# A conditioned transformer block on eight cores: new orders of the engines in attention, the second norm by tile, weighing by banks, scores over four row groups

**Profiler page.** One profiled execution on the slowest core, in us unless ns is written; L12 is line 12 of the kernel. 1 busy time (PEld: TensorE's weight loads), 2 busy tenths in 40 slices (PEclk: granted clock), 3 DMA queues, 4 the chain that ended last, 5 costly groups with the idle time before them and its releaser, 6 DMA issues.

```text
span 116.4 us, 2379 instructions; the slowest of 8 cores (112.8 to 116.4 us)
## 1 busy us (share of the span) xinstructions
PE 98.1 (84%) x939; PEld 84.4 (72%) x939; DVE 57.8 (50%) x154; ACT 54.1 (46%) x113; POOL 43.7 (38%) x62
## 2 busy tenths in 40 slices
PE   5959899595499999989939939998999869999980
PEld 1326599384389999867829826867999769999970
DVE  5865980454644022234994090208538994454312
ACT  3684610934756239265055239216497020896000
POOL 7525830704504501918710001700488997000000
PEclk9999999999655599999995555569999999999998
DMA  4999999926899994000000000000000001100011
GB/s 93 238 274 304 218 195 323 397 92 156 236 221 198 226 191 99 0 6 0 0 3 6 0 0 0 0 0 0 6 0 0 0 7 49 51 0 0 0 51 51
DMA packets 5118, 10.74 MB, mean 92 GB/s; under 512 B 522, under 2 KB 2738, under 8 KB 5012
## 3 DMA queue, kind: packets, MB, share of 16 engines
q1 hardware_dynamic: 5088, 10.58, 35.4%
q10 hardware_dynamic: 20, 0.02, 0.2%
HBM read 9.97 MB, written 0.63 MB: 91 GB/s over the span
## 4 chain that ended last, share of the span: by engine, by line
PE 54%; DMA 13%; DVE 12%; ACT 10%; issue 4%; SPq 4%; POOL 1%; DVEq 0%; ACTq 0%
DMA raw<-in_w_v 13%; PE ring L756 10%; PE ring L903 9%; PE ring L762 7%; PE score L840 7%; PE pv L861 5%; PE ring L881 4%; PE pt L849 4%; PE ring L810 3%; ACT wfc L326 2%; PE ring L883 2%; DVE probs L533 2%; DVE row_max L526 2%; PE ring L821 1%; DVE h L575 1%
## 5 line engine op out<-in xcount | busy, mean ns | idle before, releaser
L756 PE MATMUL ring<-tok,wfc 128*128 128x256 f32 x126 | 16.2, 285 | 0.5 <-DVE tok L582 0.3
L756 PEld LDWEIGHTS ring<-tok,wfc 128*128 128x128 f32 x126 | 15.5, 188 | 1.1 <-issue 0.5
L762 PE MATMUL ring<-tok,wqk 128*128 128x256 f32 x98 | 15.5, 307 | 0.6 <-issue 0.6
L271 POOL TENSOR_TENSOR wfc<-fc_raw,wfc 128x288 fp32r<-128x288 f32 (+1 forms) x12 | 9.2, 796 | 16.6 <-ACT wfc L326 9.9
L762 PEld LDWEIGHTS ring<-tok,wqk 128*128 128x128 f32 x98 | 13.8, 208 | 1.3 <-issue 1.0
L903 PE MATMUL ring<-wfc,g_hi 128*128 128x288 f32 x72 | 14.6, 297 | 0.0
L271 POOL TENSOR_TENSOR wfc<-raw,wfc 128x288 fp32r<-128x288 f32 x9 | 7.2, 799 | 17.3 <-ACT wfc L326 16.4
L849 PE MATMUL pt<-ident,probs 128*128 128x128 f32 x32 | 7.0, 357 | 7.0 <-ACT probs L356 7.0
L840 PEld LDWEIGHTS score<-qkt 18*64 18x64 f32 x256 | 10.2, 165 | 2.4 <-issue 1.4
L903 PEld LDWEIGHTS ring<-wfc,g_hi 128*128 128x128 f32 x72 | 11.5, 189 | 0.0
L840 PE MATMUL score<-qkt 18*64 18x64 f32 x256 | 11.3, 255 | 0.3 <-ACT qkt L342 0.3
(11 more groups left out here) (125 smaller groups left out, 173.3 us busy)
## 6 DMA issues: line engine op xcount, KB each, us to landing
fc_raw<-in_w_fc SPq DMA_DIRECT2D x3, 576.0 KB, 16.9
ada_space<-in_w_late SPq DMA_DIRECT2D x1, 1296.0 KB, 15.0
raw<-in_w_fc SPq DMA_DIRECT2D x3, 432.0 KB, 6.5
ada_space<-ada_scratch SPq DMA_DIRECT2D x4, 288.0 KB, 11.2
ada_space<-ada_scratch SPq DMA_DIRECT2D x2, 576.0 KB, 11.9
raw<-in_w_qk SPq DMA_DIRECT2D x3, 288.0 KB, 8.2
ada_space<-in_w_early SPq DMA_DIRECT2D x1, 648.0 KB, 7.1
x_sb<-in_x SPq DMA_DIRECT2D x2, 288.0 KB, 5.3
```

Source lines behind the costliest of these rows:

```text
L271: last = pool.tensor_tensor(to[:, part], of[:, part], upper[:, part], ALU.subtract)
L756: return mm(to[0:count, 0:HT], w[:, of_w, channels], tok[:, of_tok, half(g_)], start=k == 0, stop=k == len(PASSES) - 1)
L762: return mm(to[:, kind * HT:(kind + 1) * HT], wqk[:, of_w, at:at + P], tok[:, of_tok, half(g_)], start=start, stop=stop)
```

**Old kernel.**

| | before |
|---|---|
| time, median of 2 runs | 118.97 us (118.9 to 119.04) |
| the profiled execution's own time | 118.21 us |
| its span on the slowest core | 116.4 us |
| spans of the 8 cores | 112.8 to 116.4 us |
| granted clock, median of die 0 | 0.892 |
| TensorE busy | 98.1 us (84%) |
| VectorE, ScalarE, GpSimd busy | 57.8, 54.1, 43.7 us |

**Reference program.**

```python
ada = silu(c) @ W_ada + b_ada
shift_msa, scale_msa, gate_msa, shift_mlp, scale_mlp, gate_mlp = split(ada, 6)
h = layernorm(x) * (1 + scale_msa) + shift_msa
qkv = h @ W_qkv + b_qkv                      # 16 heads of 18 channels
attn = softmax(q k^T * 18 ** -0.5)           # over 64 tokens of one sequence
x = x + gate_msa * ((attn @ v) @ W_proj + b_proj)
h = layernorm(x) * (1 + scale_mlp) + shift_mlp
x = x + gate_mlp * (gelu(h @ W_fc1 + b_fc1) @ W_fc2 + b_fc2)
```

**Change tried.** Its parts:

- Queries and keys of the first half: the last two of the seven passes are made chunk by chunk, so that chunks are ready one after the other, and ScalarE copies them ahead of its work on the value weights. The value weights are loaded before the late conditioning weights.
- The first norm of the second half is modulated, copied and split in one instruction for two blocks of channels instead of one each.
- `scores(p)` makes all 16 heads of a tile in one row, with the four row groups in turn, into both banks; it waits until both banks have been read.
- `weigh_values(p, b)` waits for one bank of transposed probabilities, and each bank of them is freed for itself.
- The second norm is transposed, copied and split for one tile of 128 tokens at a time, in the ring; the outputs of the last tile go through the ring too.
- The inverse roots of tiles 2 and 3 are made one by one, and `down(0)` can be cut in two.
- The lists of TensorE, ScalarE and VectorE through attention are made anew, and GpSimd's at the end of attention.

The diff, cut to these parts:

```diff
-RING_ORDER = ([("qk", 0, c) for c in range(3)] + [("ada",), ("v", 0), ("v", 1), ("qk", 1, 0), ("qk", 1, 1), ("ot", 0)]
-              + [("qk", 1, 2), ("pr", 0), ("qk", 1, 3), ("ot", 1), ("pr", 1), ("v", 2), ("v", 3), ("ot", 2), ("pr", 2)]
-              + [("fc1", 0, c) for c in range(2)] + [("pr", 3)]
-              + [("fc1", 0, c) for c in range(2, FC)] + [("fc2", 0), ("fc2", 1)]
+RING_ORDER = ([("qk", 0, c) for c in range(3)] + [("ada",), ("qk", 1, 0), ("qk", 1, 1), ("v", 0), ("qk", 1, 2), ("v", 1), ("qk", 1, 3)]
+              + [("ot", 0), ("pr", 0), ("ot", 1), ("pr", 1), ("v", 2), ("v", 3), ("ot", 2), ("ln", 0), ("ln", 1), ("pr", 2)]
+              + [("fc1", 0, c) for c in range(2)] + [("ot", 3)] + [("fc1", 0, c) for c in range(2, 5)] + [("pr", 3)]
+              + [("fc1", 0, c) for c in range(5, 8)] + [("ln", 2), ("fc1", 0, 8), ("fc2", 0), ("ln", 3), ("fc2", 1)]
               + [("fc1", 1, c) for c in range(FC)] + [("fc2", 2), ("fc2", 3)])
 LATE_KINDS = LATE // C
...
+            sp.dma_start(v_raw, w_v).then_inc(s_v_ld, 16)
             sp.dma_start(wada_late[0:KADA], w_late).then_inc(s_late, 16)
-            sp.dma_start(v_raw, w_v).then_inc(s_v_ld, 16)
-            sp.dma_start(wproj[:, :, :], w_proj).then_inc(s_proj_ld, 16)
             for n in range(3):
                 sp.dma_start(fc1_raw[:, n, :], w_fc1[:, n, :]).then_inc(s_fc1_ld[n], 16)
+            sp.dma_start(wproj[:, :, :], w_proj).then_inc(s_proj_ld, 16)
...
-            for n in range(FC):
+            def fc2_lo(n):
                 lo(10 + n, wfc2[:, 1, n, :], fc2_raw[:, n, :], wfc2[:, 0, n, :], 10 + n // 3)
-                if n == FC // 3 - 1:
-                    roots(0, 1, 3)
-                elif n == 2 * FC // 3 - 1:
-                    roots(1, 1, 4)
-            for c in range(FC):
+            def g_lower(c):
                 pool.wait_ge(s_g_hi, c + 1)
                 pool.tensor_tensor(g_lo[:, c, :], g32[:, c % 2, :], g_hi[:, c, :], ALU.subtract).then_inc(s_g_lo[0], 1)
-                if c == FC // 2:
-                    roots(TH, TH, 5)
+            pool.wait_ge(s_w_lo, FC1_LO)
+            roots(0, 1, 3)
+            fc2_lo(0)
+            roots(1, 1, 4)
+            for n in range(1, FC):
+                fc2_lo(n)
+            g_lower(0)
+            roots(2, 1, 5)
+            for c in range(1, 6):
+                g_lower(c)
+            roots(3, 1, 6)
+            for c in range(6, FC):
+                g_lower(c)
             pool.wait_ge(s_bfc2, 16)
...
-                act.wait_ge(ready["ht2"], g_ * 2 + 1)
-                nc.scalar.activation(tok[:, A_HI:B_LO:2, half(g_)], score[0][:, :].rearrange("p (n t) -> p n t", n=2),
+            def t2_hi(t):
+                act.wait_ge(ready["ln"], t + 1)
+                of = bank("ln", t)
+                nc.scalar.activation(tok[:, A_HI:B_LO:2, cols(t)], of[:, 0:2 * P].rearrange("p (n t) -> p n t", n=2),
                                      ACT.Copy).then_inc(s_t2_hi, 1)
-                act.wait_ge(ready["ht2"], g_ * 2 + 2)
-                nc.scalar.activation(tok[0:RW, R, half(g_)], score[1][0:RW, 0:HT], ACT.Copy).then_inc(s_t2_hi, 1)
+                nc.scalar.activation(tok[0:RW, R, cols(t)], of[0:RW, 2 * P:3 * P], ACT.Copy).then_inc(s_t2_hi, 1)
             def gelu(g_, c):
                 k = g_ * FC + c
...
                 return a.rearrange("p (h d) -> p h d", d=D)
             hi(s_qk_ld[0], 16, heads[A_HI], by_head(qk_raw[:, 0, :]))
+            t1_hi(0)
             hi(s_qk_ld[1], 16, heads[B_HI], by_head(qk_raw[:, 1, :]))
-            t1_hi(0, 0)
-            t1_hi(0, 1)
+            t1_hi(1)
             hi_rest(s_qk_ld[2], 16, heads[R], by_head(qk_raw[:, 2, :]))
-            t1_hi(0, 2)
+            t1_hi(2)
+            for c in range(HEADS4 // 2):
+                take_qk(0, c)
             hi(s_v_ld, 16, wv[:, A_HI, :], v_raw[:, 0, :])
             hi(s_v_ld, 16, wv[:, B_HI, :], v_raw[:, 1, :])
             hi_rest(s_v_ld, 16, wv[:, R, :], v_raw[:, 2, :])
-            for c in range(HEADS4 // 2):
-                take_qk(0, c)
+            t1_hi_both()
+            t1_hi_second_rest()
             act.wait_ge(ready["ada"], 1)
             nc.scalar.activation(ada_sb[:, :], bank("ada")[:, 0:C], ACT.Copy).then_inc(s_ada_row, 1)
-            t1_hi(1, 0)
-            t1_hi(1, 1)
+            exp(0, 0)
+            fc1_hi(0)
+            take_qk(1, 0)
+            exp(0, 1)
+            fc1_hi(1)
+            take_pt(0, 0)
+            take_qk(1, 1)
             act.wait_ge(s_ones, 2)
-            fc1_hi(0)
-            t1_hi(1, 2)
-            exp(0, 0)
             take_v(0)
-            exp(0, 1)
-            take_pt(0, 0)
+            exp(1, 0)
+            take_pt(0, 1)
+            exp(1, 1)
             take_v(1)
-            take_pt(0, 1)
-            fc1_hi(1)
-            exp(1, 0)
-            exp(1, 1)
+            take_qk(1, 2)
             take_pt(1, 0)
-            take_qk(1, 0)
+            fc1_hi(2)
+            take_qk(1, 3)
             take_pt(1, 1)
-            take_qk(1, 1)
-            fc1_hi(2)
             take_ot(0)
-            take_qk(1, 2)
-            take_qk(1, 3)
             fc2_hi(0)
+            exp(2, 0)
             take_ot(1)
-            exp(2, 0)
-            fc2_hi(1)
+            take_pt(2, 0)
             exp(2, 1)
             take_v(2)
-            take_pt(2, 0)
+            take_pt(2, 1)
+            fc2_hi(1)
+            fc2_hi(2)
             exp(3, 0)
-            take_pt(2, 1)
             take_v(3)
-            exp(3, 1)
-            nc.scalar.activation(table[0:1, 1:2], ident[0:1, 0:1], ACT.Gelu_apprx_tanh)
             take_pt(3, 0)
-            fc2_hi(2)
-            take_pt(3, 1)
             take_ot(2)
             t2_hi(0)
+            exp(3, 1)
+            t2_hi(1)
+            take_pt(3, 1)
+            nc.scalar.activation(table[0:1, 1:2], ident[0:1, 0:1], ACT.Gelu_apprx_tanh)
+            gelu(0, 0)
             take_ot(3)
-            for c in range(FC):
+            for c in range(1, 7):
                 gelu(0, c)
-            t2_hi(1)
+            t2_hi(2)
+            gelu(0, 7)
+            gelu(0, 8)
+            t2_hi(3)
             for c in range(FC):
                 gelu(1, c)
...
+            def modulate_both(op):
+                held = both_blocks().rearrange("p n (q l) -> p n q l", l=L)
+                which = 0 if op is ALU.mult else 2
+                by = mod_t[:, which:which + 2, SH:B].unsqueeze(3).to_broadcast([P, 2, SH, L])
+                if op is ALU.mult:
+                    dve.wait_ge(s_ht1, 3)
+                    v.tensor_tensor(held, held, by, op).then_inc(s_scaled, 1)
+                else:
+                    dve.wait_ge(s_scaled, 4)
+                    v.tensor_tensor(held, held, by, op).then_inc(s_mod, 1)
+            def modulate_second_rest(op):
...
+            def t1_lo_both():
+                dve.wait_ge(s_t1_hi, 4)
+                v.tensor_tensor(tok[:, A_LO:R:2, half(1)], both_blocks(), tok[:, A_HI:B_LO:2, half(1)], ALU.subtract).then_inc(s_t1, 1)
...
-            def t2_lo(g_):
-                dve.wait_ge(s_t2_hi, g_ * 2 + 1)
-                v.tensor_tensor(tok[:, A_LO:R:2, half(g_)], score[0][:, :].rearrange("p (n t) -> p n t", n=2),
-                                tok[:, A_HI:B_LO:2, half(g_)], ALU.subtract).then_inc(s_t2, 1)
-                dve.wait_ge(s_t2_hi, g_ * 2 + 2)
+            def t2_lo(t):
+                of = bank("ln", t)
+                dve.wait_ge(s_t2_hi, 2 * t + 2)
+                v.tensor_tensor(tok[:, A_LO:R:2, cols(t)], of[:, 0:2 * P].rearrange("p (n t) -> p n t", n=2),
+                                tok[:, A_HI:B_LO:2, cols(t)], ALU.subtract).then_inc(s_t2, 1)
                 rows = slice(REM, 2 * REM)
-                v.tensor_tensor(tok[rows, R, half(g_)], score[1][rows, 0:HT], tok[rows, R, half(g_)],
-                                ALU.subtract).then_inc(s_t2, 1)
+                v.tensor_tensor(tok[rows, R, cols(t)], of[rows, 2 * P:3 * P], tok[rows, R, cols(t)], ALU.subtract).then_inc(s_t2, 1)
...
             dve.wait_ge(s_mod_tr, 2)
             v.tensor_copy(mod_r[:, :, :], ring[2][0:RW, 0:2 * GAP].rearrange("p (g s) -> p g s", g=2)[:, :, 0:B]).then_inc(s_mod_t, 1)
             dve.wait_ge(s_mod_t, 2)
-            modulate(0, 0, ALU.mult)
-            modulate(0, 1, ALU.mult)
-            modulate(0, 0, ALU.add)
-            modulate(0, 1, ALU.add)
-            t1_lo(0, 0)
-            modulate(0, 2, ALU.mult)
-            t1_lo(0, 1)
-            modulate(0, 2, ALU.add)
-            t1_lo(0, 2)
+            modulate(0, ALU.mult)
+            modulate(1, ALU.mult)
+            modulate(0, ALU.add)
+            modulate(1, ALU.add)
+            modulate(2, ALU.mult)
+            t1_lo(0)
+            modulate(2, ALU.add)
             k = root(TH, TH, 2, k)
+            t1_lo(1)
+            t1_lo(2)
             normalise(2)
             normalise(3)
-            modulate(1, 0, ALU.mult)
```

(233 more changed lines are left out.)

54 lines of the change are left out of this document (31 added, 23 removed).

**Forecast.** From 22 to 78 us TensorE was taken as the bound, slowed by waits and a falling clock. Terms of 1.5 + 4.5 + 2 + 2 = 10 us took 118.97 to 109.0 us, between 104.5 and 115.0.

**Effect.** The kernel now needs 12.1% less time.

The kernel after takes 104.95 us (median of 11 runs, 104.0 to 107.67) against 119.37 us for the kernel before in the same calls (10 runs). The ratio is 0.8794, with a 95% interval from 0.8748 to 0.884: 14.4 us are gone. In some executions the cores of a die show a lower clock and the kernel is slower: times here are medians of all executions, ratios leave the slower ones out and so differ a little from the quotients of the medians, and four profiles (before with its waits filled, after with the old order, with the old start and with two row groups) are of slower executions.

A forecast was written before the change was run, and what follows sets the result against it.

The forecast's parts named there:

- the four terms of the sum: From 22 to 78 us: earlier start 1.5, shorter waits for exponentials 4.5, faster scores 2 and clock 2 us; sum 10 us.
- The clock gives back 2 us: TensorE's clock before the MLP: a full clock would give back 4.2 and 4.6 us; 2 us taken.
- both falls: TensorE's clock falls after half-busy stretches: 14 us at 0.70 and 12 us at 0.53, priced at 4.2 and 4.6 us.
- The early start is worth 1.5 of 2.5 us: First scores start some 2.5 us earlier, with late conditioning behind them; 1.5 us counted, since part meets the wait for exponentials.
- The waits for exponentials shrink by 4.5 of 7.0 us: TensorE's three waits in attention: earlier first maximum, queries, keys and second tile's scores before the first transpose save 4.5 us.
- Scores over four row groups gain 2 us: Eight score rows, some 11 us, bound by the array: four row groups could halve them or do nothing; 2 us taken.
- The MLP doesn't change: Behind 78 us the MLP is nearly all TensorE and does not change.
- The way to 122 us: Finer second norm makes engines wait around last tile's softmax and first MLP products: about 122 us; slower by over 2% 0.06.

**Why the range held, and which steps were mis-sized.**

The forecast was 109.0 us (104.5 to 115.0), faster with a chance of 0.83. The measured time is 104.95 us, ratio 0.8794: the direction and the range held, and the gain was 14.4 us where 10 had been summed. The range held by 0.45 us at its lower end, and each of the four terms of the sum was too small, two of them by far.

The main cause: attention and the stretch ahead of it got shorter by 9.3 us at the full clock, and by another 5.1 us because TensorE is idle less in these stretches (busy for 7.82 of 8 us where it was 3.06 of 6 us, on the slowest cores), and its clock falls for a shorter time. Both come from one square of four kernels. With useless products in TensorE's waits the kernel before took 0.941 of its time, the kernel after took 0.879, and the kernel after with its own waits filled 0.863. So 0.941 - 0.863 of 119.37 us is the change at the full clock, and the rest of the 14.4 us is the clock's. Each share is uncertain by about 1.5 us. Of the part at the full clock, about a third lies ahead of the first score (10.9 us to 7.5 us in the two filled kernels); the rest, 3.1 us up to the last tile's scores and 2.5 us from there to the MLP, is a sum of shorter score rows (up to 3.0 us), shorter waits and the finer second norm, which were not all separated.

- "The clock gives back 2 us." This is the step that failed most. The forecast read rightly that each fall followed a stretch in which TensorE was busy for half of the time, and priced both falls at 4.2 and 4.6 us, but it held that most of the second would remain and then took 2 us, less than the first fall alone, for which it gave no reason. The square gives 5.1 us. Filling the waits shortened the stretch from the first score to the last tile's by 3.5 us before and by 0.3 us after, and the one from there to the MLP by 4.7 and 1.9 us: the first fall gave back nearly all of its price and the second more than half. On the slowest cores the 14 us at 0.70 are gone, but 8 us at 0.78 stand behind a gap of 2.3 us; at the last tile some 18 us at 0.51 to 0.53 became 7 us at 0.63. Four other cores kept a short fall at 25 us (0.79 from 24 to 32 us). The Trainium skill, "TensorE: Matmul & The Clock Gate", Part 1, says that "the default state is throttled, and activity releases the throttle". The traces agree: with 29 products that compute nothing, five of the eight cores of the kernel before stood at 1.00 through attention, and the kernel took 7.1 us less.
- "The early start is worth 1.5 of 2.5 us." Mis-sized. From the first product of queries and keys to the first score took 10.6 us before and 7.5 us after, 3.1 us less. Before, ScalarE waited 5.4 us for the load of the value weights and copied queries and keys only behind its work on them. With the old order of copies and loads alone put back, the kernel after took 107.89 us, 0.917 of before; the first score came 2.1 us later and the median span rose by 2.7 us. The other 1.0 us fits the late conditioning, moved behind the first scores, which was not tried alone. No later wait met the early start, against the forecast's discount of 1 us.
- "The waits for exponentials shrink by 4.5 of 7.0 us." The size was right, they fell by 4.9 us to 2.1 us. Half of the mechanism was wrong. The forecast had the products of queries and keys and the second tile's scores fill the gap. With those put back behind the first transposes, and the late conditioning (1.7 us) left behind the first scores, the kernel took 105.57 us, ratio 0.873, no slower than the kernel after at 0.879. Moved ahead, the queries and keys also brought a new wait of 1.6 us for their tokens, which the forecast didn't have. By the traces, what closed the gap is the other half: VectorE takes the first maximum early and modulates two blocks in one instruction, so the first exponential starts 3.2 us after the first score and not 6.2 us. The late conditioning, now behind the scores, fills part of what is left. VectorE's order was not tried alone, and neither were the orders around the second half's waits.
- "Scores over four row groups gain 2 us." Too little, though of the right kind. A tile's row fell from 1.91 to 1.16 us at the full clock, 3.0 us for four tiles; the scores alone, put into the kernel before, took 4.1 us off it, where some of the rows ran at the low clock and all rows together fell from 11.3 to 6.3 us. With two row groups in place of four, the kernel after took about 1.5 us more by the medians, with no interval.
- "The MLP doesn't change." Held: 37.6 us before, 37.1 us after.
- The way to 122 us, in which a finer second norm makes the engines wait on each other around the last tile: it did not come. A wait of 1.4 us for the norm's rows stands there, where one of 1.7 us stood before, and beside it a new one of 0.7 us for the third tile's outputs. The norm by tile and the weighing by banks were not tried alone, so what they bring of the 2.5 us that the last tile's stretch lost with all waits filled (17.2 to 14.7 us) stays open.

**What to carry to other kernels.**

Where the granted clock falls behind half-idle stretches, price it first, with useless products in the waits: one such run tells at least what the clock costs, and a second one on the changed kernel tells how much of the gain is the clock's and how much is the change's. Look at every core, as one unfilled wait can let the clock of the slowest core fall all the same. A wait of the busy engine can be closed by moving the engines that feed it, and not only by finding other work for it; here the feeding chain lost 3.0 us. Look at how long that chain is before reordering the products. A saving ahead of the first dependent stage carried to the end in full here; discount it only for a later wait that can be named.

**What the runs showed of the hardware.**

- Score products of 18x64 by 64, float32: 64 instructions took 1.91 us with two groups of rows writing one bank at a time, and 1.16 us with four groups in turn over two banks, both at a granted 1.00. At half clock the same were 3.32 and 1.98 us. The Trainium skill, "TensorEngine Tiling (Array Packing)", Gotcha 1, says that row tiles write to different PSUM banks and can't access the same bank simultaneously. The traces fit that, but four groups and two banks came together in every run, so which of them counts was not separated.
- All eight cores of the kernel after show a granted 1.00 from 78 to 96 us, in the MLP. There 63 products of 128x256 took 7.6 us, before and after alike.
- One instruction of weighing and the next stood 2.3 us apart on one core with no releaser ("issue" in its waits), while the DMA share of the stretch was 0.94; core 2 showed 0.9 us of the same kind at the same instruction. What it waited for the profile doesn't tell.
- The same wait did not make the clock fall on every core. From 22 to 32 us TensorE was busy for 8.39 us on seven cores of the kernel after, and the granted clock of that stretch was 0.83 on four of them and 1.00 on three.
